# Picking and transposing the selected rows in one TensorE step instead of two with a copy between

## What was changed

The pick and the join become one step. The rows of x are the stationary operand, in tiles of 64 columns, and the one-hot matrix streams past, so that the selected rows come out transposed; the even and odd rows (`j`) accumulate in PSUM. The two copies of the parts, the regrouping constants that GpSimd prepared, the zero fill of the one-hot tile (now 10 columns wide instead of 32) and the warming matmul between pick and join are left out.

```diff
-        one_hot = sb("one_hot", [X_P, FIRST, 2, PART])
-        regroup = sb("regroup", [P, FIRST, TOPK])
-        parts = sb("parts", [P, D])
+        one_hot = sb("one_hot", [X_P, FIRST, 2, TOPK])
...
-            pool.memset(one_hot[:, :, :, :], 0.0).then_inc(consts_done, 1)
-            pool.memset(regroup[:, :, :], 0.0).then_inc(regroup_done, 1)
             pool.memset(head_mask[:, :], 0.0).then_inc(mask_done, 1)
-            for i in range(2 * FIRST):
-                pool.wait_ge(regroup_done, i + 1)
-                pool.affine_select(out=regroup[:, i // 2, :], in_=regroup[:, i // 2, :], compare_op=ALU.not_equal, fill=1.0,
-                                   base=-PART * i, pattern=[[-1, TOPK]], channel_multiplier=1).then_inc(regroup_done, 1)
-            pool.wait_ge(regroup_done, 2 * FIRST + 1)
...
-            def copy_parts():
-                act.wait_ge(parts_ps_done, 1)
-                nc.scalar.activation(parts[:, 0:D // 2], parts_ps[0], ACT.Copy).then_inc(parts_done, 1)
...
-            def copy_parts():
-                dve.wait_ge(parts_ps_done, 2)
-                nc.vector.tensor_copy(parts[:, D // 2:D], parts_ps[1]).then_inc(parts_done, 1)
...
-            dve.wait_ge(consts_done, 6)
+            dve.wait_ge(consts_done, 5)
...
-            def pick_rows():
+            def pick_rows_transposed():
                 pe.wait_ge(hot_done, 1)
-                for half in range(2):
+                for t in range(DT):
                     for b in range(FIRST):
                         for j in range(2):
-                            at = (2 * b + j) * PART
-                            last = nc.tensor.matmul(parts_ps[half][at:at + PART, :], one_hot[:, b, j, :],
-                                                    x_sb[0:X_P, b, j, half * (D // 2):(half + 1) * (D // 2)],
-                                                    start=True, stop=True)
-                    last.then_inc(parts_ps_done, 1)
-
-            def join_rows():
-                pe.wait_ge(regroup_done, 2 * FIRST + 1)
-                pe.wait_ge(parts_done, 2)
-                for t in range(DT):
-                    for j in range(P // TILE):
-                        last = nc.tensor.matmul(picked_ps[0][j * TILE:(j + 1) * TILE, t * FIRST * TOPK:(t + 1) * FIRST * TOPK],
-                                                parts[:, t * P + j * TILE:t * P + (j + 1) * TILE],
-                                                regroup[:, :, :].rearrange("p b q -> p (b q)"), start=True, stop=True)
+                            for k in range(P // TILE):
+                                c = t * P + k * TILE
+                                at = (t * FIRST + b) * TOPK
+                                last = nc.tensor.matmul(picked_ps[0][k * TILE:(k + 1) * TILE, at:at + TOPK],
+                                                        x_sb[0:X_P, b, j, c:c + TILE], one_hot[:, b, j, :],
+                                                        start=(j == 0), stop=(j == 1), skip_group_check=True)
                 last.then_inc(picked_T_ps, 1)
...
-            pe.wait_ge(consts_done, 6)
+            pe.wait_ge(consts_done, 5)
             transpose_scores(0)
             keep_warm(WARM_CHOICE)
             spread_idx()
-            pick_rows()
-            keep_warm(WARM_PARTS)
-            join_rows()
+            pick_rows_transposed()
             pe.wait_ge(wq_in, 16)
             project_queries(0)
```

More of the change, by code:

```diff
@@ L43 @@
 QK_UNITS = 2 * QK_STEPS
-WARM_WEIGHTS, WARM_SCORES, WARM_CHOICE, WARM_PARTS = (256,), (512, 256, 128), (512, 256, 256), (128,)
+WARM_WEIGHTS, WARM_SCORES, WARM_CHOICE = (256,), (512, 256, 128), (512, 256, 256)
 FIRST = GROUPS[0][1]
-PART = 32
 TILE = 64
@@ L138, in build @@
         idx_ps = misc_ps[1][0:X_P, N:N + FIRST * TOPK]
-        parts_ps = [logits_ps[0][:, k, 0:D // 2] for k in range(2)]
         row_idx_ps = misc_ps[1][0:BQ, N + FIRST * TOPK:N + FIRST * TOPK + 1]
@@ L151, in build @@
         consts_cleared, consts_done, vec_consts = sem("consts_cleared"), sem("consts_done"), sem("vec_consts")
-        regroup_done, mask_done = sem("regroup_done"), sem("mask_done")
+        mask_done = sem("mask_done")
         score_w_ps_done, score_w_done = sem("score_w_ps_done"), sem("score_w_done")
@@ L155, in build @@
         idx_diag_done, idx_moved, idx_ready = sem("idx_diag_done"), sem("idx_moved"), sem("idx_ready")
-        idx_spread, hot_done, parts_ps_done, parts_done = sem("idx_spread"), sem("hot_done"), sem("parts_ps_done"), sem("parts_done")
+        idx_spread, hot_done = sem("idx_spread"), sem("hot_done")
         gathered = sem("gathered")
@@ L323, in copy_mix @@
                                      ACT.Copy).then_inc(mix_out[half], 1)
-            copy_parts()
             copy_queries(0)
@@ L400, in mark_rows @@
                 nc.vector.tensor_tensor(
-                    one_hot[:, :, :, 0:TOPK],
+                    one_hot[:, :, :, :],
                     idx_ps.rearrange("p (b q) -> p b q", b=FIRST).unsqueeze(2).broadcast_to([X_P, FIRST, 2, TOPK]),
                     row_name[:, :, :].unsqueeze(3).broadcast_to([X_P, FIRST, 2, TOPK]), ALU.is_equal).then_inc(hot_done, 1)
-            def copy_parts():
-                dve.wait_ge(parts_ps_done, 2)
-                nc.vector.tensor_copy(parts[:, D // 2:D], parts_ps[1]).then_inc(parts_done, 1)
             def move_idx():
```

## The computation

```python
# x: (8, 224, 512), ctx: (8, 750, 512), H = 16 heads of 32, TOPK = 10
scores = jnp.einsum('bnd,d->bn', x, score_w[0]) + score_b[0]
_, topk_idx = jax.lax.top_k(scores, TOPK)
sparse_hidden = jnp.take_along_axis(x, topk_idx[:, :, None], axis=1)
q = (sparse_hidden @ Wq.T + bq)      # then split in heads
k = (ctx @ Wk.T + bk)
v = (ctx @ Wv.T + bv)
attn = softmax(q k^T * scale)
attn_out = (attn @ v) @ out_w.T + out_b
out = x.at[arange(B)[:, None], topk_idx].set(attn_out)
```

## Where the time went without the edit

| | |
|---|---|
| time, median of 3 | 144.82 us |
| the profiled execution: time | 144.85 us |
| the profiled execution: span | 142.8 us |
| PE busy | 135.8 us (95%), 1314 instructions |
| DVE busy | 81.8 us (57%) |
| ACT busy | 23.5 us (16%) |
| POOL busy | 4.9 us (3%) |
| granted TensorE clock, mean | 0.999 |
| chain that ended last | PE 74%, DMA 11%, DVE 4% |

### One profiled run, no edit

The page is one execution under the profiler, slowest core; times in us unless marked ns, Lnnn a source line. Parts: engine busy times, 40 slices in busy tenths (PEclk is TensorE's granted clock), DMA queues, the critical chain, the costliest instruction groups (busy, mean ns, idle before and its releaser), DMA issues.

```text
span 142.8 us, 3060 instructions
## 1 busy us (share of the span) xinstructions
PE 135.8 (95%) x1314; PEld 127.7 (89%) x1314; DVE 81.8 (57%) x215; ACT 23.5 (16%) x49; POOL 4.9 (3%) x25
## 2 busy tenths in 40 slices
PE   7997999999999999999999999999999999999980
PEld 5544998998999998999999999999999999998970
DVE  2987577877970559088872485077218704754350
ACT  3001060003412141003140032004101400311110
POOL 6100000030000000000000000000000000000002
PEclk9999999999999999999999999999999999999999
DMA  4999999999968089999989993996880181000001
GB/s 160 393 398 423 417 406 417 436 413 400 421 235 351 0 296 404 257 384 429 430 353 316 304 360 103 315 343 254 244 299 25 32 358 55 0 0 5 0 5 46
DMA packets 5918, 37.45 MB, mean 262 GB/s; under 512 B 945, under 2 KB 945, under 8 KB 3602
## 3 DMA queue, kind: packets, MB, share of 16 engines
q1 hardware_dynamic: 5488, 36.93, 67.8%
q0 software_dynamic: 128, 0.33, 0.7%
q10 hardware_dynamic: 290, 0.01, 0.1%
HBM read 33.43 MB, written 3.83 MB: 261 GB/s over the span
## 4 chain that ended last, share of the span: by engine, by line
PE 74%; DMA 11%; DVE 4%; SPq 4%; issue 3%; POOLq 1%; ACT 1%; POOL 0%; DVEq 0%
PE mix_ps L749 37%; PE logits_ps L732 23%; DMA x_sb<-x_lines_dram 11%; PE logits_ps L718 8%; SPq L191 2%; PE logits_ps L682 2%; PE logits_ps L648 1%; PE mix_ps L682 1%; DVE product L363 1%; POOLq L58 1%; ACT probs L317 1%; DVE o_T L510 1%; PE misc_ps L764 1%; SPq L184 1%; DVE heads L507 1%
## 5 line engine op out<-in xcount | busy, mean ns | idle before, releaser
L749 PE MATMUL mix_ps<-probs,ctx_r 125*128 125x160 f32 x384 | 54.0, 300 | 0.2 <-ACT probs L317 0.2
L749 PEld LDWEIGHTS mix_ps<-probs,ctx_r 125*128 125x128 f32 x384 | 52.6, 190 | 1.0 <-issue 0.9
L732 PE MATMUL logits_ps<-qk,ctx_c 128*125 128x160 f32 x240 | 33.4, 299 | 0.0
L732 PEld LDWEIGHTS logits_ps<-qk,ctx_c 128*125 128x125 f32 x240 | 32.9, 188 | 0.0
L458 DVE TENSOR_REDUCE col_max<-logits_ps 125x160 f32<-125x960 f32 x8 | 9.2, 1154 | 25.7 <-PE logits_ps L732 21.3
L718 PE MATMUL logits_ps<-qk,ctx_c 128*125 128x160 f32 x144 | 20.5, 301 | 0.0
L718 PEld LDWEIGHTS logits_ps<-qk,ctx_c 128*125 128x125 f32 x144 | 19.6, 188 | 0.5 <-issue 0.4
L321 ACT ACTIVATE mix<-mix_ps 128x320 f32<-128x320 f32 x16 | 7.0, 440 | 64.4 <-PE mix_ps L749 64.4
L496 DVE TENSOR_REDUCE prob_sum<-probs 125x160 f32<-125x960 f32 x8 | 14.6, 1836 | 4.0 <-ACT probs L317 4.0
L317 ACT ACTIVATE probs<-probs 125x480 f32<-125x480 f32 x16 | 9.3, 603 | 28.4 <-DVE probs L490 28.4
L363 DVE CUSTOM_DVE_ANT_0 product<-x_sb,score_w_sb 112x512 f32<-112x512 f32 x16 | 10.4, 688 | 1.7 <-DMA x_sb<-x_lines_dram 1.7
(11 more groups left out here) (107 smaller groups left out, 79.9 us busy)
## 6 DMA issues: line engine op xcount, KB each, us to landing
ctx_r<-ctx_rows_dram SPq DMA_DIRECT2D x8, 1536.0 KB, 7.0
ctx_c<-ctx_cols_dram SPq DMA_DIRECT2D x6, 1500.0 KB, 8.9
x_sb<-x_lines_dram SPq DMA_DIRECT2D x8, 512.0 KB, 10.5
out_dram<-x_sb SPq DMA_DIRECT2D x8, 448.0 KB, 13.0
ctx_c<-ctx_cols_dram SPq DMA_DIRECT2D x3, 750.0 KB, 17.4
wq_sb<-wq_dram SPq DMA_DIRECT2D x1, 1024.0 KB, 8.3
wk_sb<-wk_dram SPq DMA_DIRECT2D x1, 1024.0 KB, 11.1
wv_sb<-wv_dram SPq DMA_DIRECT2D x1, 1024.0 KB, 9.2
```

Source lines behind the costliest of these rows:

```text
L732: last = nc.tensor.matmul(logits_ps[n][0:S_P, t // BANK_T, (t % BANK_T) * HQ:(t % BANK_T + 1) * HQ], ctx_c[n][:, f, t, :], qk[:, b, f, :], ...
L749: last = nc.tensor.matmul(mix_ps[half][:, f * HQ:(f + 1) * HQ], ctx_r[n][0:S_P, t, c:c + P], probs[n][:, t, :], start=(t == 0), stop=(t == ...
```

## Measured

Change in run time: +1.3%.

The changed kernel took 146.85 us (median of 10 runs, 145.85 to 147.70) against 144.83 us before: ratio 1.0131, 95% interval [1.0096, 1.0167]. It is slower, by 1.3%. The profiled execution of the changed kernel took 146.81 us, with a span of 144.5 us and a mean granted clock of 0.971 (before: 0.999).

A forecast was written before the change was run, and what follows sets the result against it. The prediction took the DMA of the last x rows, through scores and second transpose, to bound the front; minus 0.3 us at the pick plus 0.3 us of wait gave 0: 144.8 us, 8 in 10 between 144.5 and 145.1.

The forecast's parts named there:

- What bounds the front: First batch's logits: TensorE waits 0.36 us at the second transpose of scores, behind VectorE and the last x rows' DMA.
- The cost of the new step: One-step pick between one-hot rows and query projection: 64 passes, about 2.05 us like the projection, replacing a 2.36 us chain.
- No gain at the end: About 0.3 us saved at the pick is lost at the second transpose, where the wait grows to 0.66 us.
- That the work behind the pick keeps its old durations: Between pick and second transpose: TensorE comes 0.3 us earlier, as the new step saves; minus 0.3, plus 0.3, sum 0.
- The clock: Around the first logits, granted clock falls from 1.00, half-speed matmuls over some 3 us add about 3 us; all slower outcomes 0.10.

## Afterwards

### Why the prediction of no change was wrong

**The main cause.** TensorE's granted clock fell from 1.00 to 0.50 during the new pick and stayed there from 13.22 to 20.05 us of the profiled execution. The same query projection behind the pick took 3.61 instead of 2.05 us, the folding of the key weights 3.67 instead of 2.36 us, and the second transpose of scores came 1.74 us later. All 12 listed executions of the changed kernel show a lowered mean clock (0.988 or less); of the kernel before, 6 of 38 do (0.972). With 60 streamed columns in each of the 64 pick passes instead of 10 the clock stayed up in all nine executions (0.993 or more), and the kernel took 1.0088 times the time before [1.0060, 1.0117], against 1.0131 [1.0096, 1.0167] for the change as it is.

What is left then is a second loss, which shows itself when the clock is held. The change puts 30 more TensorE passes ahead of the logits, and with the 60 columns TensorE stood still for 1.49 us among the key-bias passes, eight short passes just ahead of the logits. In the profiled execution that made the transpose 0.72 us late, and the span was 0.7 us longer than before. With the clock held and half of the pick's passes left out as well (the odd rows were not picked) there was no pause, and the kernel took 1.0012 times [1.0001, 1.0024] the time before. The two losses do not add within one execution: in the profiled one of the changed kernel TensorE was so slow that it reached the place at 21 us, long after the instruction packet that ended at 18.35 us, and there was no pause; its whole 1.74 us is the clock's. How the other executions of the changed kernel divide between the two is not shown.

**What bounds the front: right for the kernel before.** The forecast said that the end hangs on the last rows of x, through the scores and the second transpose, and that TensorE only waits there. With the clock held and half of the pick left out TensorE was 1.71 us early at the logits, waited 1.31 us at the transpose, and the transpose came at 24.17 us, against 24.23 before.

**The cost of the new step: right.** The forecast took it from the query projection's 64 passes, 2.05 us; it measured 2.09 us.

**No gain at the end: right as far as it went.** A gain of some tenths of a microsecond ahead of that wait is not seen at the end. Within the 0.36 us that TensorE waited at the transpose, a small loss would not be either.

**That the work behind the pick keeps its old durations: wrong, and this is the step that failed.** The forecast added up minus 0.3 us for the pick, plus 0.3 us of wait, sum 0. It priced the pick alone and took all the work behind it from the trace of before, at a clock of 1.00. TensorE started its logits at 21.25 instead of 18.99 us, 2.26 us late: it began the projection 0.53 us earlier, then lost 1.48 us until the folding of the key weights began and 1.31 us in the folding, nearly all at the low clock. The wait at the transpose and what overlaps there took up 0.52 us of that, and 1.74 us went to the end, where the span grew by 1.7 us.

**The clock: named, but priced as a rarity.** The forecast gave a falling clock, from many short passes without the warming matmul, as the strongest way to be slower, 147.8 us, but put only one chance in ten on all slower outcomes. It rested on the clock of 1.00 in one trace of before, in which TensorE had streamed 256 columns in every pick pass; the 16 wide passes went, and 64 narrow ones came. Its price of about 3 us for the fall was too high as well: 2.26 us at the logits and 1.74 us at the end. The removed warming matmul, which the forecast named too, is not the cause: without it the kernel before took 0.9989 times its time [0.9969, 1.0010].

What in the passes brings the fall is not settled. The width of the stream decided it between the pick of 10 and that of 60 columns, with the same passes and weights, but it is not all: with 64 columns and 128-column weight tiles the clock fell in two of four executions, and in one execution of the kernel before without its warming matmul it fell at 14.54 us, behind the wide passes. Two warming matmuls of 256 columns behind the narrow pick left the clock up in two of four executions, and in the traced one of these the narrow pick ran at 1.00 throughout; warming matmuls of 128 columns put between its narrow passes did not hold the clock in any of four (1.0256 times [1.0181, 1.0330]). Why stays open.

**The instructions: not in the forecast at all.** It counted passes for their time and never as instructions to be fetched. That it is their number is shown from the other side: the kernel before, its pick untouched, with 30 narrow warming passes more in an earlier gap, paused 1.48 us after the third key-bias pass, exactly where the kernel with 60-column passes pauses, at 19.63 instead of 18.47 us, and 221 passes stand ahead of the pause in both. Both pauses, and one of 0.91 us with two warming matmuls behind the narrow pick (222 passes ahead of it), ended 1.27 to 1.40 us after a 16 KB packet on the instruction queue. That the pause is a wait for that packet is inferred from this; the profile shows no releaser. It bears on a passage of the Trainium skill, "Runtime: NRT & Kernel Launch", section "Instruction fetch mechanics": an engine's instructions are refilled in 16 KiB blocks, the next one fetched while the current one runs, at a cost that is mostly hidden. The packets here have that size. If the pause is that wait, the cost was not hidden in this stretch, with the DMA share at 1.0 and passes of some 30 ns: 1.48 and 1.49 us, and the measurement decides.

### What to carry to other kernels

Ahead of a wait, price what a change does to the engine's later work too: compare what the engine does in the stretch around the change, streamed columns and clock, before taking any duration behind it as given, and read the clock of many executions before calling its fall rare. Count TensorE's instructions where many short passes follow each other while the DMA queues are full: a few dozen more can bring a pause onto a path that had no wait, here 1.49 us. And when one cause is removed and only part of the time returns, look at the new chain before settling on the first cause.

### What the runs showed of the hardware that I had not expected

- The clock fell while TensorE was busy (0.71 us of the microsecond from 11 us and all of the one from 12 us, mostly in 10-column passes); with 60-column passes and the same busy time it stayed at 1.00. In the kernel before without its warming matmul it fell in one traced execution at 14.54 us, without any 10-column pass.
- A pause of 0.91 to 1.49 us without a semaphore, behind 221 or 222 TensorE passes in three kernels, 1.27 to 1.40 us after a 16 KB instruction packet that itself took 1.04 to 1.11 us.
- 32 pick passes with 128-column weights and 64 streamed columns took 3.79 us (118 ns each), 64 passes with 64-column weights and 60 streamed columns 2.08 us (33 ns each).
